# The circular convolution transposes the raw images in pairs and takes scale, shift and position afterwards; images 1 to 3 are finished inside the token loop

**Profile.** How to read it: one execution, slowest core, us unless ns; L and a number is a source line. 1 busy time by engine, 2 the same in 40 slices (tenths; PEclk the granted TensorE clock), 3 DMA queues, 4 the chain that set the end, 5 groups by cost and what they waited for, 6 DMA issues and landing times.

```text
span 387.6 us, 8665 instructions; the slowest of 8 cores (378.2 to 387.6 us)
## 1 busy us (share of the span) xinstructions
PE 352.8 (91%) x2881; PEld 290.1 (75%) x2881; DVE 307.1 (79%) x949; ACT 266.4 (69%) x607; POOL 247.9 (64%) x330
## 2 busy tenths in 40 slices
PE   6686989998998898979999998999999999998985
PEld 2454768876887687868878887888788888886752
DVE  6378477645798899976899999998988888887595
ACT  1368377435888777856878886888788888884152
POOL 0144131003588889875889886888899989988041
PEclk9668999999999999977999999999999999998599
DMA  7998100000000000000000000300000030000016
GB/s 196 228 183 181 31 2 4 2 3 2 0 3 1 1 3 2 0 0 3 0 3 0 3 0 2 125 2 3 1 3 0 3 125 2 2 2 1 2 36 212
DMA packets 3335, 13.26 MB, mean 34 GB/s; under 512 B 1228, under 2 KB 2316, under 8 KB 2604
## 3 DMA queue, kind: packets, MB, share of 16 engines
q1 hardware_dynamic: 3292, 12.72, 13.5%
HBM read 7.91 MB, written 4.82 MB: 33 GB/s over the span
## 4 chain that ended last, share of the span: by engine, by line
PE 55%; DVE 13%; issue 10%; DMA 9%; POOL 6%; ACT 3%; SPq 2%; POOLq 0%; DVEq 0%; ACTq 0%
DMA x<-in_x 9%; PE p_out L772 4%; PE p_out L726 4%; PE p_tok L699 4%; PE p_hid L679 3%; PE p_out L679 3%; PE p_hid L680 3%; PE p_hid L681 3%; PE p_out L680 3%; PE p_out L681 3%; PE p_qkv L679 3%; PE p_qkv L680 3%; PE p_qkv L681 3%; PE p_tok L665 2%; PE p_ch L674 2%
## 5 line engine op out<-in xcount | busy, mean ns | idle before, releaser
L454 POOL TENSOR_TENSOR hid_lo<-hid,hid_hi 128x448 fp32r<-128x448 f32 x55 | 62.2, 1148 | 1.1 <-ACT hid_hi L1275 1.1
L1261 ACT ACTIVATE first<-p_qkv 112x192 f32<-112x192 f32 x112 | 36.7, 328 | 32.2 <-PE p_qkv L681 30.2
L1268 ACT ACTIVATE hid<-p_hid,b 128x448 f32<-128x448 f32 x84 | 53.6, 638 | 7.5 <-PE p_hid L681 4.7
L1275 ACT CAST hid_hi<-hid 128x448 fp32r<-128x448 f32 x84 | 48.2, 575 | 7.4 <-PE p_out L681 6.5
L1402 POOL TENSOR_TENSOR ln_r<-ln_ve,pool_k 112x4 f32<-112x4 f32 x28 | 28.2, 1007 | 27.2 <-DVE ln_ve L990 26.7
L1411 POOL TENSOR_TENSOR xn_lo<-xn,xn_hi 96x448 fp32r<-96x448 f32 x28 | 31.8, 1137 | 11.8 <-ACT xn_hi L1245 11.7
L1006 DVE TENSOR_REDUCE ss<-first 112x32 f32<-112x384 f32 x56 | 30.6, 546 | 9.4 <-ACT first L1262 9.3
L679 PE MATMUL p_qkv<-w_qkv_lo,xn_hi 96*112 96x288 f32 x112 | 35.9, 320 | 0.0
L679 PE MATMUL p_out<-hid_lo,w_2p_hi 128*96 128x448 f32 x84 | 32.7, 389 | 3.3 <-issue 3.3
L1262 ACT COPY first<-p_qkv 112x192 f32<-112x192 f32 x112 | 35.5, 317 | 0.0
L460 POOL TENSOR_TENSOR shared<-shared,y 112x384 f32<-112x384 f32 x27 | 23.4, 873 | 18.3 <-DVE y L1047 18.3
(11 more groups left out here) (204 smaller groups left out, 1015.1 us busy)
## 6 DMA issues: line engine op xcount, KB each, us to landing
x<-in_x SPq DMA_DIRECT2D x3, 1176.0 KB, 19.1
out<-x SPq DMA_DIRECT2D x3, 1176.0 KB, 6.3
shared<-in_circ SPq DMA_DIRECT2D x2, 1176.0 KB
out<-x SPq DMA_DIRECT2D x7, 168.0 KB, 2.6
x<-in_x SPq DMA_DIRECT2D x3, 336.0 KB, 4.5
hid<-in_fc_w SPq DMA_DIRECT2D x2, 144.0 KB, 5.6
const<-in_consts SPq DMA_DIRECT2D x1, 208.0 KB, 5.5
x<-in_x SPq DMA_DIRECT2D x1, 168.0 KB, 6.6
```

What stands on the lines that cost most here:

```text
L454: ops.tensor_tensor(hid_lo[:, m], hid[:, m], hid_hi[:, m].bitcast(F32), ALU.subtract).then_inc(s_hid_lo[m], 1)
L1261: nc.scalar.activation(sqr[:, k, :], src[0:TOK, 0:2 * C], ACT.Square, scale=ROOT_SCALE)
L1268: nc.scalar.activation(hid[:, m], p_hid[:, 0:TILE], ACT.Silu, bias=b_1[:, m:m + 1]).then_inc(s_silu, 1)
L1275: nc.scalar.copy(hid_hi[:, m], hid[:, m]).then_inc(s_hid_hi, 1)
```

**Timings so far.**

- time, median of 3 (lowest to highest): 387.74 us (387.19 to 388.21)
- profiled execution: 389.39 us, span 387.6 us on the slowest core (378.2 to 387.6)
- PE / DVE / ACT / POOL busy: 352.8 / 307.1 / 266.4 / 247.9 us
- granted TensorE clock, mean per core: 0.946 to 0.975
- idle bf16 matmuls (L560): 89, 29.2 us
- normalised tokens, first and last of 28 (L1236): 84.8 us, 330.8 us

**Computes.**

```python
# x: (32, 96, 56, 56); gn = group norm over 3 channels and all pixels of an image, no gain
x = x + L0(gn(x))      # per channel: circular convolution along h, 56 taps, of gn(x) + pe[c, h]; + bias[c]
x = x + L1(gn(x))      # tokens = pixels, 96 channels
# L1: mid = silu(LN(x) @ fc1 + b1) @ fc2 + b2;  q, k, v = x @ qkv, q and k of unit norm per head
#     o = 0.5 v + q (k^T v) / pi over all tokens of an image, unit norm per head;  out = (o + mid) @ proj + b
```

**Patch.** The forward step transposes x itself, one column of two images at a time (the two images are neighbours in `x1`, with 8 unused rows between them). Scale and shift are taken out of it: the transposed columns plus (b + pe*std) are convolved, and the factor a (1/std) enters when the result is added to x. VectorE, not ScalarE, empties the forward transposes, adding the transposed offset; ScalarE and GpSimd have no part in the forward step any more. The bias moves into the second norm's mean and into `b_2`. Images 2 and 3 go back pair by pair, two adds of 224 elements per step. The opening has images 0 and 1 forward, their convolution and image 0 back; the forward steps, all 12 parts and the way back of images 2 and 3 lie in the slots, which have twelve gaps each. Images 1, 2 and 3 are loaded in four pieces, and the circulant matrix ahead of the weights.

```diff
-KEEP_FIRST, KEEP_LAST, KEEP_LATE = 16, 6, 2
-KEEP = dict(mean=4, var=3, fwd=1, conv=3, back=4)
+KEEP_FIRST, KEEP_LAST = 16, 6
+KEEP = dict(mean=4, var=3, back=1)
...
+BETWEEN = {2: [("setup", 0)], 3: [("setup", 1)], 5: [("setup", 2)], 6: [("setup", 3)], 7: [("setup", 4)],
+           8: stats("in", 2)[0:2], 9: stats("in", 2)[2:4], 10: stats("in", 2)[4:6], 11: stats("in", 2)[6:]}
+def opening():
+    steps = kept(stats("in", 0) + gn_steps("in", 0) + stats("in", 1) + gn_steps("in", 1) + [("pet", 0)] + forward(0))
+    for p, part in enumerate(conv_parts(0)):
+        steps += kept([part]) + BETWEEN.get(p, [])
+    for q in range(QUADS):
+        steps += kept([("back", 0, q)]) + [("stats", "mid", 0, q - 1)] * (q > 0)
+    aggr, mean, var, shift = gn_steps("mid", 0)
+    others = stats("in", 3)
+    steps += [("stats", "mid", 0, QUADS - 1), aggr] + others[0:1] + kept([mean]) + others[1:2] + kept([var]) + others[2:4]
+    return steps + [shift, ("keep", KEEP_LAST)]
...
-FILL_GAPS = (1, 4, 7, 9)
-PARTS = [
-    (conv_parts(1)[FILLING:], 0, 2),
-    (quads(["back"], 1), 1, 2),
...
-    (quads(["back"], 2), 22, 2),
...
-    (quads(["back"], 3), 50, 4),
...
+FILL_GAPS = tuple(range(12))
+PARTS = [
+    (stats("in", 3)[4:], 0, 2.7),
+    (quads(["back"], 1), 0, 4.2),
+    (stats("mid", 1), 7, 5.6),
+    (gn_steps("in", 2), 1, 4.6),
+    (gn_steps("in", 3), 7, 3.4),
+    ([("pet", 1)], 21, 2.7),
+    (forward(1), 29, 2.2),
+    (gn_steps("mid", 1), 53, 5.8),
+    (conv_parts(1), 62, 3.4),
+    (pairs(1), 102, 2.4),
+    (stats("mid", 2), 113, 5.4),
+    (stats("mid", 3), 127, 9.6),
+    (gn_steps("mid", 2), 147, 2.4),
+    (gn_steps("mid", 3), 210, 1.2),
 ]
...
-            def conv_fwd(i, q):
...
-                for k in range(CH):
-                    src = xg[:, place, k].rearrange("p r h -> p (r h)")[:, 0:CTOK]
+            def conv_fwd(g, j):
...
+                src = x1[:, i:i + PAIR, :].rearrange("p i (h w) -> p (i h) w", w=S)[:, 0:CTOK]
                 for k in range(CH):
+                    mm = pe.transpose(dst[0:CTOK, C * k:C * k + C], src[:, :, CH * j + k], ident[0:C, 0:C])
...
             def conv(g, p):
...
-                if not is_early(("conv", g, p)):
-                    keep_clock(dst, KEEP_LATE)
...
+            def conv_fwd(g, j):
+                dve.wait_ge(s_fwd, fwd_count(g, j))
+                dve.wait_ge(s_pet_out, g + 1)
+                dve.tensor_tensor(xt[:, :, group_cols(g, j)], bank_of["fwd", g, j][0:CTOK, 0:CH * C].rearrange("p (k c) -> p c k", k=CH),
+                                  spread(pe_t[:, g, :], CH), ALU.add).then_inc(s_fwd_out, 1)
...
+                for r, i in enumerate(CONV_GROUPS[g]):
+                    dve.scalar_tensor_tensor(out=pair_rows(g, j, r), in0=columns[:, COLUMNS[r]:COLUMNS[r] + S], scalar=gn_a["in"][:, i, :],
+                                             in1=pair_rows(g, j, r), op0=ALU.mult, op1=ALU.add).then_inc(s_back_out, 1)
...
-            def quad_out(i, q):
...
-            def scale_quad(i, q):
...
-            def add_position(i, q):
...
```

More of the change, by code:

```diff
@@ L127, in quads, with forward, pairs @@
     return [(kind, image, q) for q in range(QUADS) for kind in kinds]
[L130 to L135, removed]
+def forward(group):
+    return [("fwd", group, j) for j in range(FWD_STEPS)]
+def pairs(group):
+    return [("pair", group, j) for j in range(FWD_STEPS)]
 def joined(parts):
     return [step for part in parts for step in part]
-def on_vector(image, q):
-    return q in {0: (0, 4, 5), 1: (0, 2, 4, 6), 2: (0, 2, 4, 6), 3: (0, 1, 2, 3, 4, 5, 6)}[image]
 def conv_parts(group):
@@ L184 @@
[L184 to L207, removed]
@@ L226 @@
+PLACED = sorted(((int(first + every * i), step) for steps, first, every in PARTS for i, step in enumerate(steps)),
                 key=lambda x: x[0])
@@ L271, in build @@
         b_2 = sb("b_2", [C, 1])
[L274 to L278, removed]
+        x1 = sb("x1", [C, B, SECOND * S])
+        k_cols = CH * 2 * C
+        first = sb("first", [128, 3 * k_cols])
         sqr = first[0:TOK, 0:k_cols].rearrange("p (k c) -> p k c", k=CH)
         kv = first[0:TOK, k_cols:3 * k_cols].rearrange("p (n k c) -> p n k c", n=2, k=CH)
-        xt = sb("xt", [CTOK, C, B * WP])
+        xt = sb("xt", [CTOK, C, GROUPS * S])
         xs = sb("xs", [C, 2, TILE])
@@ L340, in build @@
         s_memset = sem("s_memset")
-        s_load0 = [sem(f"s_load0_{p}") for p in range(len(PIECES))]
-        s_load = [None] + [sem(f"s_load{i}") for i in range(1, B)]
+        s_load = [[sem(f"s_load{i}_{p}") for p in range(len(PIECES))] for i in range(B)]
         s_store = sem("s_store")
@@ L345, in build @@
             {k: sem(f"s_gn_{n}_{k}") for k in NORMS} for n in ("st", "mv", "mean", "far", "e", "var", "ve", "a", "ab")]
-        s_scaled, s_pe_s, s_xg, s_fwd, s_fwd_out = sem("s_scaled"), sem("s_pe_s"), [sem(f"s_xg{k}") for k in range(XG_RING)], sem("s_fwd"), sem("s_fwd_out")
+        s_gn_ag, s_std, s_pe_s, s_pet, s_pet_out, s_fwd, s_fwd_out = [
+            sem(f"s_{n}") for n in ("gn_ag", "std", "pe_s", "pet", "pet_out", "fwd", "fwd_out")]
         s_conv, s_conv_out, s_back, s_back_out = sem("s_conv"), sem("s_conv_out"), sem("s_back"), sem("s_back_out")
@@ L413, in spread, with pair_rows, group_of, group_cols @@
             return ap.unsqueeze(2).broadcast_to([ap.shape[0], ap.shape[1], n])
-        def quad(i, q):
-            return x1[:, i, :].rearrange("p (h w) -> p w h", w=S)[:, PAIR * CH * q:PAIR * CH * (q + 1), :]
         def quad_rows(i, q):
[L421 to L425, removed]
-        def quad_count(i, q):
[L429 to L445, removed]
+            return x1[:, i, 0:L].rearrange("p (h w) -> p h w", w=S)[:, :, PAIR * CH * q:PAIR * CH * (q + 1)]
+        def pair_rows(g, j, r):
+            return x1[:, CONV_GROUPS[g][r], 0:L].rearrange("p (h w) -> p h w", w=S)[:, :, CH * j:CH * (j + 1)]
+        def group_of(i):
+            return next(g for g, images in enumerate(CONV_GROUPS) if i in images)
+        def group_cols(g, j):
+            return slice(S * g + CH * j, S * g + CH * (j + 1))
+        def fwd_count(g, j):
+            return FWD_STEPS * g + j + 1
+        BY_IMAGE, BY_PAIR = CONV_GROUPS[0], 1
+        def quad_count(i, q):
+            if i in BY_IMAGE:
+                return QUADS * i + q + 1
+            return QUADS * len(BY_IMAGE) + PAIR * (PAIR * q + 1) + CONV_GROUPS[BY_PAIR].index(i) + 1
+        def pair_count(j):
+            return QUADS * len(BY_IMAGE) + PAIR * (j + 1)
+        def channel_mean(norm, i):
+            return gn_mv[norm][:, i, 0:1] if norm == "in" else gn_biased[:, i, :]
         def part_count(g, p):
@@ L496, in build @@
         latest = {}
-        uses = [step for step in CONV_ORDER if step[0] in ("mean", "var", "fwd", "conv", "back")]
+        uses = [step for step in CONV_ORDER if step[0] in ("mean", "var", "pet", "fwd", "conv", "back", "pair")]
         for number, step in enumerate(uses):
@@ L502, in build, with stats_count @@
             latest[id(chosen)] = step
+        def stats_count(norm, i):
+            taken = [step for step in CONV_ORDER if step[:2] == ("stats", norm)]
+            return 1 + max(place for place, step in enumerate(taken) if step[2] == i)
         def emptied(step):
@@ L510, in emptied @@
                 return s_gn_ve[step[1]], step[2] + 1
+            if kind == "pet":
+                return s_pet_out, step[1] + 1
             if kind == "fwd":
-                return s_fwd_out, quad_count(step[1], step[2])
+                return s_fwd_out, fwd_count(step[1], step[2])
             if kind == "conv":
                 return s_conv_out, part_count(step[1], step[2])
-            return s_back_out, quad_count(step[1], step[2])
+            if kind == "back":
+                return s_back_out, quad_count(step[1], step[2])
+            return s_back_out, pair_count(step[2])
         block = ctx.enter_context(nc.Block())
@@ L524, in _, with load @@
                        (w_qkv, qkv_w), (w_p[:], proj_w), (b_1[:], fc1_b)]
[L525 to L529, removed]
+            def load(i):
+                for p, (first, end) in enumerate(PIECES):
+                    part = slice(TILE * first, TILE * end)
+                    sp.dma_start(x1[:, i, part], x_d[i, :, part]).then_inc(s_load[i][p], 16)
+                    if (i, p) == (0, 1):
+                        sp.dma_start(const[:], consts).then_inc(s_ident, 16)
+            load(0)
             for dst, src in [(vecs[:], vecs_d), (pe_c[:], pe_d)]:
                 sp.dma_start(dst, src).then_inc(s_vecs, 16)
+            load(1)
+            for r, col in enumerate(COLUMNS):
+                sp.dma_start(circ[col:col + S], circ_d).then_inc(s_circ[r], 16)
             for dst, src in weights:
                 sp.dma_start(dst, src).then_inc(s_const, 16)
[L534 to L539, removed]
+            load(2)
+            load(3)
             stores = 0
@@ L545, in _ @@
                     sp.wait_ge(s_fin, n + 1)
```

(89 more changed lines are left out.)

78 lines of the change are left out of this document (24 added, 54 removed).

**After the run.** Change in run time: +4.2%.

| | before | after |
|---|---|---|
| time, median | 387.98 us | 405.31 us |
| ratio, 95% interval | | 1.0425 (1.034 to 1.0509) |
| profiled execution | 389.39 us | 401.91 us |
| its spans over the cores | 378.2 to 387.6 us | 391.2 to 400.1 us |

The changed kernel is slower by 4.25%. One of four executions of each ran in a slower state of the chip (433.86 and 404.39 us); it counts in the medians and is left out of the ratio.

What follows compares the result with a forecast made beforehand. TensorE was taken to bound the opening and the slots, with VectorE close behind in the slots. 387.7 us less 16 us in the opening plus 13 us in the slots gave 385 us, range 377 to 393 us.

Steps and rivals of the forecast that it cites:

- TensorE bounds both places; VectorE is close behind.: Opening and slots with L0 work: TensorE busy 70.2 of 84.3 us and 143.4 of 155.7 us; VectorE 134.0 us in the slots.
- Slot 0 at 68 to 69 us, 16 us earlier.: Opening: 32 us of TensorE work leaves, about half comes off, so slot 0 starts 16 us before today's 84.3 us.
- Taking 39 of them out: Opening: 39 fewer idle matmuls at 0.33 us each, counted as 13 us of the TensorE work that leaves.
- 16 us more TensorE work in the slots.: Slots: 9 + 10 us of forward and convolution work come back, less 2.6 us of idle matmuls, on an engine 92% busy.
- not by 13: Slots: VectorE gets about 13 us more, from 14 forward evacuations (8 us), two norm chains and twice as many half-size adds.
- Twelve gaps a slot spread this better; the slots grow by 13 us.: Slots: better spreading may fill 2 to 4 us of today's 12 us of idle; the slots grow by 13 us.
- bunching in slots 2 to 11: Slots 2 to 11: bunched steps may use up the 2 to 4 us of idle filled; no separate size given.
- The clock drops as the idle matmuls are gone: Slots: with one shared PSUM bank and VectorE near full, they grow 21 us, total 393 us; slower by over 0.3%: 0.34.
- The tail is untouched.: Tail after the slots: the change leaves it as it was, adding nothing to the sum.

Runs made afterwards that it cites:

- experiment 1: The changed kernel with three idle matmuls put back ahead of each of the 12 convolution parts of the opening; 400.54 us, ratio to before 1.0318.
- experiment 5: The changed kernel with idle matmuls: three per opening convolution part, two per way-back quad, three per way-back and norm step in slots 0 to 2; 400.22 us.
- experiment 7: The changed kernel with idle matmuls: three per opening convolution part, two per way-back quad, ten ahead of slot 0, 52 in slots 0 and 1; 395.98 us.
- experiment 8: The changed kernel with idle matmuls: three per opening convolution part, two per way-back quad, fourteen ahead of slot 0, 92 in slots 0 and 1; 404.71 us.
- experiment 9: The changed kernel with idle matmuls in the opening only (three per part, two per quad, ten ahead of slot 0) and a second PSUM bank in slots 0 and 1; 396.09 us.

**Why the prediction was wrong.**

Forecast were 385 us and a range of 377 to 393 us; measured were 405.31 us against 387.98 us, 4.25% slower. The main cause is that the slots into which the work moved were already nearly full on TensorE, so that the moved matmuls cost nearly their own time there. On core 0, where the clock was full in both kernels, the stretch from slot 3 to slot 12 grew from 79.8 to 100.0 us, with 26.0 us more work on the PSUM bank that all late steps share; on all eight cores it took 100.0 to 101.0 us, after 79.8 to 85.1 us before. With the small matmuls of the 12 late convolution parts left out (11.6 us) the kernel took 394.45 us instead of 405.31 us. Two smaller causes add to it. Slots 0 to 2 grew by 10.0 us, at a low TensorE clock (0.51 on core 0) and with gaps. The opening shrank by 7.8 us only, as the convolution ran at a clock of 0.50 from 40 to 60 us on seven of eight cores.

- **"TensorE bounds both places; VectorE is close behind."** Right for slots 3 to 11 and for the convolution. In the slots with the late convolution TensorE was busy 35.1 of 36.0 us; in those with the way back of images 2 and 3 VectorE was busy 31.7 of 33.8 us. In slots 0 to 2 TensorE idled 4.3 of 30.7 us, mostly waiting for VectorE.
- **"Slot 0 at 68 to 69 us, 16 us earlier."** This step failed. It began 8.6 us earlier between the slowest cores (84.8 to 76.2 us). What the forecast left out is the clock that the real matmuls have once the idle ones between them are gone. The convolution ran at 0.51 of the full clock, 29.95 of 30.0 us busy, a part's matmuls at 1.67 us instead of 0.97 us. On the one core on which the clock stayed full without idle matmuls, the convolution took 20.5 us and slot 0 began at 65.0 us. With three idle matmuls put back ahead of each part, two ahead of each quad and ten ahead of slot 0, slot 0 began at 68.4 to 72.2 us; with 52 more in slots 0 and 1 the kernel took 395.98 us, without them and with a second bank there 396.09 us. Apart from that one core, the forecast value was thus reached only with idle matmuls that the forecast had counted as gone. Taking 39 of them out was credited with 13 us, at 0.33 us each; that is a mean over times of high and low clock: in experiment 1, core 5, they took 0.22 us each ahead of convolution parts, at 1.00, and 0.41 us each at 0.50. At 0.22 us each the 39 come to an estimated 9 us. No gain came of it: the kernel before, with its own idle matmuls cut in the same way, became 6.4 us slower (394.06 us).
- **"16 us more TensorE work in the slots."** Undersized. All work on the late bank in slots 0 to 26 rose from 20.6 to 42.5 us on core 0, by 22 us, part of it longer because of the low clock in slots 0 to 2. The way back of image 1 also has twice as many transposes as before, 56 of 56x56 instead of 28 of 120x120, which the forecast did not count. VectorE's busy time in these slots rose by 8 us, not by 13.
- **"Twelve gaps a slot spread this better; the slots grow by 13 us."** This is the step that failed most. Slots 0 to 26 grew by 28.4 us on core 0, and TensorE's busy time in them by 27.3 us: no idle time of TensorE was filled on balance. The forecast named bunching in slots 2 to 11 as something that may use up the gain, and gave it no price. The list puts the work in blocks: convolution in slots 5 to 8, where VectorE is half idle, pairs and statistics in slots 8 to 11, where VectorE is full. Idle time of TensorE in slots 3 to 11 shrank only from 8.3 to 5.7 us. Slots 12 to 26 gave back just 1.8 us.
- **"The clock drops as the idle matmuls are gone", the strongest way to the other side, slots 21 us longer and 393 us in all.** The clock did drop (0.51 in the convolution, 0.98 with three idle matmuls ahead of each part), but place and size were wrong. It was put in the slots as a whole; it was in the opening and in slots 0 to 2, and slots 3 to 11 lost 20 us without it.
- **"The tail is untouched."** Right: 51.9 us on core 0 in both.

On the slowest cores the difference of the profiled spans is only 12.5 us, as the slowest core before took 3.8 us more in slot 10 and 4.9 us more in the tail than core 0, both with a dip of its clock.

What stays open is slots 0 to 2. There TensorE waits in order, at first for VectorE's adds and norm steps. After, core 4, the start of slots 0 and 1 on PE (start, us, what, and in brackets the idle time before it and its releaser):
```profile
80.55 0.88 PE L637 MATMUL p_conv<-const,xt 56*96 56x56 f32 x8 [1.67 <-DVE x L976]
82.33 0.48 PE L588 MATMUL p_conv<-gn_mv_in,const 96*96 96x1 f32 x2 [0.91 <-DVE x L976]
82.67 0.96 PE L676 MATMUL p_ch<-const,xn_t 112*96 112x112 f32 x4
```
In the kernel before, convolution parts with two idle matmuls each stood in these gaps and TensorE was busy 19.0 of 20.7 us. Of the 10.0 us by which the stretch grew on core 0, 7.4 us are more busy time of TensorE, at a clock of 0.51, and 2.6 us more idle time. With a second bank for the late steps in slots 0 and 1 the stretch took 28.0 us instead of 30.4 us. With 52 idle matmuls in slots 0 and 1 the clock was 1.00 through all three slots on seven cores, and they took 29.5 us, as these idle matmuls are themselves 11 us of TensorE's time. How much the stretch would shrink at the full clock without them was not settled, and no run separates the low clock from the gaps that come before it. The clock fell next to such gaps: in the changed kernel with idle matmuls ahead of every kind of opening step, core 7, it was 1.00 up to 78 us and 0.50 from 80 to 106 us, behind idle spells of 1.1 and 1.8 us; on two cores it was back at 1.00 from 96 to 98 us and then fell again.

**What to carry to other kernels.**

Work moved from an opening into a steady loop is paid at the price of the loop's fullest engine in exactly the slots that receive it: sum each engine's work slot by slot, in the order of the list, before crediting any idle time. Idle matmuls are not dead time that can be booked as a gain (cutting them made the kernel before 6.4 us slower); ask what clock the real matmuls around them would have without them, and what they take at that clock (here 1.67 us a part at 0.50, 0.97 us at 1.00). Look at every core: here one of eight kept a clock of 1.00 through the convolution and took 20.5 us for it instead of 30.0 us. When a block that filled an engine's waits is moved away, ask what fills those waits afterwards.

**What the runs showed of the hardware.**

A busy TensorE alone did not bring back the full clock. In the changed kernel, core 4, it was busy 20.0 of 20.0 us from 40 to 60 us, about 14 us of it with 56x56 f32 matmuls, at a clock of 0.50; in the kernel before with fewer idle matmuls, core 3, 39.2 of 40.0 us at 0.50. With three bf16 matmuls of 512 columns ahead of each part the convolution ran at 0.98 (experiment 1, core 5). Yet the same 56x56 matmuls ran at 1.00 without any among the token work of slots 5 to 8 (core 4), and on core 6 of the changed kernel through the whole convolution (20.5 us).

The clock both rose and fell while TensorE was busy with transposes. In the opening of the changed kernel TensorE did nothing but the forward transposes from 21.4 us on, and the clock rose during them. Core 4, PE busy time and clock:
```profile
21.40:26.00 4.60, 4.60 (x30) 4.60 (x30) 3.56 (x7) 0.00 (x0) 0.00 (x0) 0.50 0.87 172
28.00:30.00 2.00, 1.62 (x15) 1.45 (x13) 2.00 (x5) 0.00 (x0) 0.00 (x0) 1.00 1.11 244
```
With one idle matmul ahead of each quad (experiment 1), the clock fell to 0.50 in the way back, in which TensorE was busy with 8 transposes per quad, at 62 us on core 5 and at 57 to 60 us on the others. With two it was 1.00 through the way back on all eight cores of experiments 5, 7 and 8 and on seven of experiment 9, and fell at 58 us on the eighth.

A convolution part's matmuls took 1.67 us at a clock of 0.50 and 0.97 us at 1.00, a factor of 1.7 for twice the clock. VectorE's copy with an added offset, transposed on its way out of PSUM, took 0.55 us for 120x384, against 0.83 us for ScalarE's copy of the same size in the kernel before.
